# Earlier first-norm statistics and separate scratch tiles in a fused scan and feed-forward layer

## The edit

The statistics pair of the last norm gets scratch tiles of its own (`wt3`, `wt4`). `fe1b` is split: its arithmetic up to the square root is emitted ahead of `evac_h1`, the rest after it. `fe1a(u + 2)` moves from behind the feed-forward stage to between its two halves, just behind the issue of the x load.

```diff
+        wt3 = sb("wt3", [128, 4], F32)
+        wt4 = sb("wt4", [128, 4], F32)
...
-            act(lambda e: e.activation(wt2[:, 0:2], wt2[:, 0:2], AF.Sqrt), reads=["wt2"], writes=["wt2"])
-            dve(lambda e: e.reciprocal(wt2[:, 0:2], wt2[:, 0:2]), reads=["wt2"], writes=["wt2"])
+            act(lambda e: e.activation(wt4[:, 0:2], wt4[:, 0:2], AF.Sqrt), reads=["wt4"], writes=["wt4"])
+            dve(lambda e: e.reciprocal(wt4[:, 0:2], wt4[:, 0:2]), reads=["wt4"], writes=["wt4"])
...
-        def fe1b(u):
-            c, s, xres, xtiles = unit_tiles(u)
+        def fe1b_a(u):
             dve(lambda e: e.tensor_scalar(st1[:, 8:12], st1[:, 0:4], -1.0 / H, None, ALU.mult, ALU.bypass),
                 reads=["st1.s"], writes=["st1.nm"])
...
             act(lambda e: e.activation(wt2[:, 0:4], wt2[:, 0:4], AF.Sqrt), reads=["wt2"], writes=["wt2"])
+
+        def fe1b_b(u):
+            c, s, xres, xtiles = unit_tiles(u)
             dve(lambda e: e.reciprocal(st1[:, 12:16], wt2[:, 0:4]), reads=["wt2"], writes=["st1.rs"])
...
                     emit_xloads(2 * u + 6)
+                    if u + 2 < NU:
+                        fe1a(u + 2)
...
         for u in range(NU):
+            if u + 1 < NU:
+                fe1b_a(u + 1)
             if u >= 1:
                 evac_h1(u - 1)
             if u + 1 < NU:
-                fe1b(u + 1)
+                fe1b_b(u + 1)
             mixer_back(u, u + 1 if u + 1 < NU else None)
...
             ffn(u)
-            emit_xloads(2 * u + 6)
-            if u + 2 < NU:
-                fe1a(u + 2)
```

More of the change, by code:

```diff
@@ L640, in ln_tile_stats_pair @@
-            dve(lambda e: e.reciprocal(wt2[:, 0:2], wt2[:, 0:2]), reads=["wt2"], writes=["wt2"])
[L641 to L644, removed]
+            dve(lambda e: e.tensor_tensor(wt3[:, 0:1], st3[:, 18:19], st3[:, 18:19], ALU.mult),
+                reads=["st3t"], writes=["wt3"])
@@ new lines, in ln_tile_stats_pair @@
+            dve(lambda e: e.tensor_tensor(wt3[:, 1:2], st3[:, 22:23], st3[:, 22:23], ALU.mult),
+                reads=["st3t"], writes=["wt3"])
+            dve(lambda e: e.tensor_scalar(wt4[:, 0:1], st3[:, 17:18], 1.0 / H, None, ALU.mult, ALU.bypass),
+                reads=["st3t"], writes=["wt4"])
+            dve(lambda e: e.tensor_scalar(wt4[:, 1:2], st3[:, 21:22], 1.0 / H, None, ALU.mult, ALU.bypass),
+                reads=["st3t"], writes=["wt4"])
+            dve(lambda e: e.tensor_tensor(wt4[:, 0:2], wt4[:, 0:2], wt3[:, 0:2], ALU.subtract),
+                reads=["wt4", "wt3"], writes=["wt4"])
@@ new lines, in ln_tile_stats_pair @@
+            dve(lambda e: e.tensor_scalar(wt4[:, 0:2], wt4[:, 0:2], EPS, None, ALU.add, ALU.bypass),
+                reads=["wt4"], writes=["wt4"])
+            act(lambda e: e.activation(wt4[:, 0:2], wt4[:, 0:2], AF.Sqrt), reads=["wt4"], writes=["wt4"])
+            dve(lambda e: e.reciprocal(wt4[:, 0:2], wt4[:, 0:2]), reads=["wt4"], writes=["wt4"])
+            dve(lambda e: e.tensor_tensor(st3[:, 18:19], st3[:, 18:19], wt4[:, 0:1], ALU.mult),
+                reads=["st3t", "wt4"], writes=["st3t"])
@@ L646, in build_program @@
+            dve(lambda e: e.tensor_tensor(st3[:, 22:23], st3[:, 22:23], wt4[:, 1:2], ALU.mult),
+                reads=["st3t", "wt4"], writes=["st3t"])
         NU = NCH * SEQS
@@ L978, in ffn @@
                         dve(lambda e, mg=mg: e.tensor_scalar(tt[mg][:, :], mo[mg][:, 0:H],
-                                                             wt2[:, mg:mg + 1], st3[:, 18 + 4 * mg:19 + 4 * mg],
+                                                             wt4[:, mg:mg + 1], st3[:, 18 + 4 * mg:19 + 4 * mg],
                                                              ALU.mult, ALU.add),
-                            reads=[f"mo{mg}", "st3t", "wt2"], writes=[f"tt{mg}"])
+                            reads=[f"mo{mg}", "st3t", "wt4"], writes=[f"tt{mg}"])
                         dve(lambda e, m=m, mg=mg, xt=xtiles[m]: e.tensor_tensor(outb[mg][:, :], xt, tt[mg][:, :], ALU.add),
@@ L1003, in tail_h1 @@
                 dve(lambda e, mg=mg: e.tensor_scalar(tt[mg][:, :], amo[mg][:, :],
-                                                     wt2[:, mg:mg + 1], st3[:, 18 + 4 * mg:19 + 4 * mg],
+                                                     wt4[:, mg:mg + 1], st3[:, 18 + 4 * mg:19 + 4 * mg],
                                                      ALU.mult, ALU.add),
-                    reads=[f"amo{mg}", "st3t", "wt2"], writes=[f"tt{mg}"])
+                    reads=[f"amo{mg}", "st3t", "wt4"], writes=[f"tt{mg}"])
                 dve(lambda e, m=m, mg=mg, xt=xtiles[m]: e.tensor_tensor(amo[mg][:, :], xt, tt[mg][:, :], ALU.add),
@@ L1020, in build_program @@
         fe1a(0)
-        fe1b(0)
+        fe1b_a(0)
+        fe1b_b(0)
         t1(0)
```

## What the kernel has to compute

```python
x = x + _layernorm(scan_layer(_layernorm(x)))   # x: [16, 4096, 1024] f32
x = x + _layernorm(ffn(x_normed))               # see below
...
# scan_layer: Bu = einsum('blh,pht->blpt', x, B_mat); a 2x2 linear recurrence over
# the 4096 positions for each of 256 states; C_mat back to 1024; + x * D_vec
...
# ffn, on _layernorm(x):
h = jnp.einsum('bsd,hd->bsh', x, bw1) + b1      # bw1, bw2: alpha * sign(w), 1024 -> 4096 -> 1024
h = jax.nn.gelu(h, approximate=False)
out = jnp.einsum('bsh,dh->bsd', h, bw2) + b2
```

## Baseline

| | before |
|---|---|
| time, median of 2 runs | 4147.19 us (4144.13 to 4150.25) |
| profiled execution, its own time | 4162.36 us |
| its span, slowest core | 4160.5 us |
| spans of the 8 cores | 4123.3 to 4160.5 us |
| granted TensorE clock, by core | 0.846 to 0.852 of full speed |
| busy: PE, DVE, ACT | 55%, 36%, 32% of the span |
| waits of PE for ACT's gelu, before L947 on pcA | 563.4 us idle, 323.5 us of it ended by L937 |
| chain that ended last, by engine | PE 45%, DVE 24%, issue 12%, DMA 11%, ACT 6% |

### Its profile

How to read it: one execution, slowest core, us unless ns; L and a number is a source line. 1 busy time by engine, 2 the same in 40 slices (tenths; PEclk the granted TensorE clock), 3 DMA queues, 4 the chain that set the end, 5 groups by cost and what they waited for, 6 DMA issues and landing times.

```text
span 4160.5 us, 44064 instructions; the slowest of 8 cores (4123.3 to 4160.5 us)
## 1 busy us (share of the span) xinstructions
PE 2285.9 (55%) x14412; PEld 1429.8 (34%) x14412; DVE 1484.6 (36%) x3188; ACT 1327.1 (32%) x2071; POOL 309.7 (7%) x580
## 2 busy tenths in 40 slices
PE   0000003665748484848576666766675758484866
PEld 0000001443435252525343444443443425252544
DVE  1000037434252616161625343333435251616132
ACT  4530002342333333332324242424232333333332
POOL 0001000000101010101010000000000101010100
PEclk9999998887979797978788788888787869797988
DMA  6687311453626171726263544444453626162745
GB/s 193 199 186 115 55 51 51 151 204 122 243 93 264 69 263 71 265 78 254 102 234 131 202 162 183 182 182 182 149 216 121 243 81 263 71 263 80 267 166 196
DMA packets 185970, 686.64 MB, mean 165 GB/s; under 512 B 78825, under 2 KB 91279, under 8 KB 118930
## 3 DMA queue, kind: packets, MB, share of 16 engines
q0 software_dynamic: 90240, 562.08, 36.5%
q1 hardware_dynamic: 86802, 88.19, 7.7%
q10 hardware_dynamic: 8704, 33.56, 2.4%
HBM read 339.84 MB, written 58.72 MB: 96 GB/s over the span
## 4 chain that ended last, share of the span: by engine, by line
PE 45%; DVE 24%; issue 12%; DMA 11%; ACT 6%; DVEq 1%; ACTq 0%; POOLq 0%; SPq 0%; POOL 0%
PE pb L930 21%; PE pcA L947 11%; PE pcB L947 11%; DVE sx L835 2%; ACT tt L832 2%; DVE u L728 2%; DMA scr_w1b<-n1tm 1%; DMA scr_a<-a2col 1%; DMA scr_w2b<-n1tm 1%; ACT junk L839 1%; PE pcA L787 1%; DMA scr_w2t<-n1tm 1%; DVE dtm L699 1%; DVE ys L740 1%; DVE u L738 1%
## 5 line engine op out<-in xcount | busy, mean ns | idle before, releaser
L930 PE MATMUL pb<-n2fm,w1s 128*128 128x256 bf16 x8192 | 1107.6, 281 | 132.5 <-DVE u L754 68.9
L930 PEld LDWEIGHTS pb<-n2fm,w1s 128*128 128x128 bf16 x8192 | 821.7, 101 | 478.6 <-issue 170.9
L937 ACT ACTIVATE gel<-pb,b1col,a1col 128x256 bf16<-128x256 f32 x1024 | 574.8, 564 | 1221.8 <-PE pb L930 1221.4
L947 PE MATMUL pcA<-w2s,gel 128*128 128x512 bf16 x2048 | 631.2, 391 | 563.4 <-ACT gel L937 323.5
L947 PE MATMUL pcB<-w2s,gel 128*128 128x512 bf16 x2048 | 629.6, 390 | 0.0
L947 PEld LDWEIGHTS pcA<-w2s,gel 128*128 128x128 bf16 x2048 | 198.7, 99 | 611.0 <-issue 586.7
L909 POOL DMA_DIRECT2D w1s<-scr_w1t x256 | 135.3, 529 | 2786.2 <-PE pb L930 2786.2
L971 DVE TENSOR_TENSOR mo<-pcA,a2rep 128x1024 f32<-128x1024 f32 x16 | 19.6, 1224 | 896.2 <-PE pcA L947 896.2
L409 PE MATMUL pcA<-amo,outb 1*128 1x512 f32 x2 | 2.0, 1122 | 556.0 <-DMA amo<-scr_a 556.0
L993 DVE TENSOR_TENSOR amo<-pcA,a2rep 128x1024 f32<-128x1024 f32 x16 | 19.6, 1224 | 801.4 <-PE pcA L947 751.0
L947 PEld LDWEIGHTS pcB<-w2s,gel 128*128 128x128 bf16 x2048 | 205.4, 100 | 257.8 <-issue 28.1
(11 more groups left out here) (302 smaller groups left out, 2475.7 us busy)
## 6 DMA issues: line engine op xcount, KB each, us to landing
w1s<-scr_w1t POOLq DMA_DIRECT2D x256, 1024.0 KB, 4.7
w2s<-scr_w2t POOLq DMA_DIRECT2D x256, 1024.0 KB, 5.1
sx<-x ACTq DMA_DIRECT2D x32, 1024.0 KB, 6.0
outb<-w SPq DMA_DIRECT2D x32, 512.0 KB, 4.7
tt<-w SPq DMA_DIRECT2D x32, 512.0 KB, 5.8
out<-outb SPq DMA_DIRECT2D x32, 512.0 KB, 3.0
out<-amo SPq DMA_DIRECT2D x32, 512.0 KB, 2.9
scr_w1b<-n1tm POOLq DMA_DIRECT2D x8, 1024.0 KB, 7.7
```

The costliest lines, as they stand in the source:

```text
L930: pe(lambda e, k=k, bk=bk, wr=wr, hbq=hbq, hf=hf: e.matmul(pb[bk][:, 0:256], w1s[wr][:, k * 512 + hbq * 128: k * 512 + hbq * 128 + 128], n ...
L937: act(lambda e, hb=hb, bk=bk, gs=gs: e.activation(gel[gs][:, :], pb[bk][:, 0:256], AF.Gelu, bias=b1col[:, hb:hb + 1], scale=a1col[:, hb:hb ...
L947: pe(lambda e, hb=hb, mg=mg, ng=ng, wr=wr, gs=gs, hbq=hbq: e.matmul(pcm[mg][:, ng * 512:(ng + 1) * 512], gel[gs][:, mg * 128:(mg + 1) * 12 ...
```

## A guess before measuring

TensorE was taken to bound most of the kernel, but to stand idle at both changed places, where other engines set the time. 4147 us + 113 (later gelus) - 39 (shorter unit end) = 4221 us, range 4190 to 4245.

## Measured

Slower: a run takes 2.2% more time than it did.

The changed kernel is slower. Its median is 4248.66 us (4232.31 to 4414.11, 11 runs), that of the kernel before 4158.06 us in the same rounds (4144.13 to 4478.26, 10 runs), and the ratio of the two is 1.0222, with a 95% interval of 1.0198 to 1.0245. On 4147 us it means +92 us (+82 to +102).

The account below looks back on a forecast made before the run.

Parts of the forecast that it names:

- the squares delay the gelu by 8.1 us per unit: Between a feed-forward stage's halves: four squares ahead of the first gelu make its table load 8.1 us later; about +113 us.
- the landing of the load: Between the halves: x tile issued at 2164.28, at VectorE at 2170.38; ScalarE stands until then before its other two squares.
- the split of the small arithmetic gives back 2.8 us per unit: At a unit's end: statistics chain and square root leave the path before the mixer's first addition; 2.8 us, 14 times, -39 us.
- the squares leaving the unit's end free nothing by themselves: At a unit's end: the squares that leave ran beside VectorE's evacuation, so their leaving saves nothing.
- The strongest way to the other side: Between the halves: x tile lands by the second square's end, squares cost +69 us, less 39; further savings give about 4140 us.
- 4147 + 113 - 39 = 4221 us: Whole kernel: 4147 us, plus 113 for the later gelus, minus 39 given back at unit ends; slower by 1.8%.
- the return of TensorE's clock: After TensorE's idle time between the halves: how its clock comes back from its lower level, named as a doubt without size.

## Review

### Why the prediction was right about the cause and short on the size

The main cause of the slower time is where the four squares of the first norm stand on ScalarE. Ahead of the second half's first gelu they hold up TensorE: 20.55 us became 28.73 us per unit between the first half's evacuation and the second half's first output matmul, +8.18 us, 14 times, 115 us. (A unit is 512 positions, and 14 of the 16 units are concerned.) With the same squares moved among the gelus and all else of the change kept, that interval was 20.60 us and the kernel took 0.9907 of the time before.

- That the squares delay the gelu by 8.1 us per unit: right, 8.18 by the mean of 8 cores. The prediction had taken the landing of the load from VectorE's sums on the same tile, and that told when ScalarE would go on. With the third and fourth square reading the first two tiles again, so that no square waited for a load, 3.17 us of it were gone; the other 5.01 us are the four squares themselves. ScalarE was only 31% busy, and that said nothing on this place.
- That the split of the small arithmetic gives back 2.8 us per unit: right, 8.18 us became 5.38 us. It was the split: with the move alone and no split the interval was 8.18 us again. And the split needs the squares to be done early: alone, it held up the evacuation by 5.02 us and the kernel took 1.008 of the time before.
- That the squares leaving the unit's end free nothing by themselves: right, by the same kernel with the move alone, which took 1.0295 of the time before.
- The strongest way to the other side, that the load lands under the squares' cover and the time ends near 4140 us: it did not. ScalarE waited 3.04 us for the load in the unit shown, and even with that wait taken away the kernel took 1.0151 of the time before.
- The step that failed is a term that the sum, "4147 + 113 - 39 = 4221 us", put at nothing: TensorE's slower work after the longer wait. The prediction named the return of TensorE's clock only as a doubt and put no price on it. The sum gives +74 us; the ratio of 1.0222 means +92 us (+82 to +102), and the traces show 6.24 us per unit, 87 us in 14, where the sum had 5.3. After the longer wait TensorE worked 5.1 us per unit at a granted clock of 0.50 (1.2 GHz) ahead of full clock, on average, where it had been 3.5 us. Half of that difference, which is what the lower clock takes, is 0.8 us, and the second half took 56.45 us in place of 55.65. That is 0.80 us per unit, 11 us of the 13 that the traces show above the sum. With the move alone, 4.6 us at the lower clock went with 56.18 us. The rest of the 13 is 0.08 us per unit on the wait and small differences in the other stages; the 5 us between the traces and the ratio lie within the ratio's interval. Why the clock came back later is not shown.
- The range ended at 4245 us and the median was 4248.66 us, 3.66 us beyond it. The range was drawn around a sum that lacked the clock, and a median of 4147 us from two runs stood for the kernel before, whose median was 4158.06 us in the later, longer rounds. The ratio applied to 4147 us gives 4239 us, inside the range, so on which side of its end the time fell is within the scatter. A range that reached as far above the sum as below it, 31 us, would have held the time.
- The chances put 0.37 on slower by over 2% and 0.60 on within 2%. The measured 2.22% (1.98 to 2.45%) lies just past the line, which its interval still holds, on the side that the missing term pushed to.

The Trainium skill, "ScalarE: Activation LUTs", "What ACT_TABLE_LOAD costs", gives 1283 ns for the load and about 1380 ns for a drain with it. The trace agrees on the load (1.28 us), but shows no such drain here: the load started 0.01 us after the last square's accumulator read had ended, and the first gelu started 1.30 us after the load did. The measurement decides; the sum had taken all its terms from rows of the trace, and none from the page.

### What to carry to other kernels

Before work is moved to an earlier place on an engine that is mostly idle, look at what is emitted right behind that place, and whether another engine is waiting for it: an in-order engine makes everything behind a wait wait too, and a load that was issued one instruction earlier has not landed (here it took 6.0 us from its issue to the first square that read it). Look for a place where the engine has a short idle time in each step of a steady loop (here 1.17 us ahead of each gelu) and drop the pieces there one by one; with the four squares placed so, the kernel took 0.9907 of the time before. Splitting a chain that goes to another engine and back pays only if its inputs are ready before the first part is emitted; test the two parts of such a change apart. And price what a longer wait does to the work right behind it, here 0.80 us per unit, and not only the wait.

### What the runs showed of the hardware

- The time that TensorE spent at the lower clock after a wait was longer behind the longer waits, but did not follow their length. Mean lower-clock time in the second half was 3.5 us after an interval of 20.55 us from the first half's evacuation to the second half's first output matmul. It was 3.6 and 4.0 us after 20.60 (squares among the gelus; split alone), 5.0 after 25.56 (no wait for the load), 4.6 after 28.65 (move alone) and 5.1 after 28.73 (the changed kernel). In single units it ran from 2.4 to 6.0 us in the kernel before, and from 2.3 to 6.0 us in the changed one. The Trainium skill, "TensorE: Matmul & The Clock Gate", Part 1, says that the cold start varies from run to run with where the work falls against a freely running monitor. The traces agree that it varies, from unit to unit within one kernel. What sets it in these kernels was not isolated and stays open.
- A square on ScalarE right after a gelu, or between the square root and a gelu, needed no table load of its own: among the gelus, gelu, square and gelu started at 2157.01, 2157.47 and 2158.74 us with none between, and the first square behind a square root, at 2183.81 us in the changed kernel, had none either.
- A sum of squares costs 1.24 us of ScalarE from start to start, 1.06 us for the activation and the rest for the accumulator read of 0.19 us.
